# Expert matmuls on unsplit fp32 operands, in a kernel of two layers on eight cores

### Which function is being tuned?

```python
logits = jnp.einsum('bld,ed->ble', x, gate_weight)
expert_k = B * L * CAPACITY                                # 3072 of 32768 logits
kth_val = jnp.sort(logits.reshape(-1))[expert_k - 1]
mask = (logits >= kth_val).astype(x.dtype)
gates = logits * mask
h = jax.nn.gelu(jnp.einsum('bld,ehd->bleh', x, w1) + b1, approximate=True)   # 8 experts, 512 hidden
y = jnp.einsum('bleh,edh->blde', h, w2) + b2.T[None, None]
out = jnp.einsum('blde,ble->bld', y, gates)
```

### Which lines change?

Both expert weights are loaded from DRAM to SBUF as they are, in stage one, and stay there; the splits on GpSimd, the store of the parts and their reload are gone. A core's own activations are copied once (ScalarE) and not split, and the gelu writes fp32 that the second layer reads as it is. Every expert matmul is one fp32 instruction of the program on 512 columns, where three on fp32r stood. All eight copies of transposed expert outputs are on ScalarE; six were on VectorE, between counts. Between the counts of the search stand 1, 4, and then by turns 2 and 3 half slots, where it was 1, 4, and then 3 each. ScalarE weighs five experts' outputs ahead of slot 33, where it weighed four ahead of the last slot.

```diff
-            sp.dma_start(raw, w1_in).then_inc(raw_in[0], 16)
-            for n in range(2 * PIECES):
-                sp.wait_ge(w_split, 2 * n + 2)
-                sp.dma_start(split_dram[n // PIECES * 2:n // PIECES * 2 + 2, :, at_tile(n % PIECES, SPLIT)].rearrange("k p t -> p k t"),
-                             halves[:, n % 2, :, :].bitcast(F32)).then_inc(w_stored[n % 2], 16)
...
+            sp.dma_start(w1s, w1_in).then_inc(w1_loaded, 16)
+            sp.dma_start(w2s, w2_in).then_inc(w2_loaded, 16)
...
-                pool.tensor_copy(hi, src).then_inc(w_split, 1)
-                pool.wait_ge(w_split, 2 * n + 1)
-                pool.tensor_tensor(lo, src, hi.bitcast(F32), ALU.subtract).then_inc(w_split, 1)
...
-            def hidden_low_part(c):
-                pool.wait_ge(m_hi, c + 1)
-                pool.tensor_tensor(hl[:, c % 4, :], h32[:, c % 2, :], hh[:, c % 4, :].bitcast(F32), ALU.subtract).then_inc(m_lo, 1)
...
-                    act.activation(h32[:, i % 2, :], ps[:, 2 + i % 2, :], ACT.Gelu_apprx_tanh, bias=vec[:, V_B1 + i:V_B1 + i + 1]).then_inc(m_gelu, 1)
-                    act.wait_ge(m_gelu, i + 1)
                     if i >= 4:
                         act.wait_ge(m_w2, i - 3)
-                    act.activation(hh[:, i % 4, :], h32[:, i % 2, :], ACT.Copy).then_inc(m_hi, 1)
+                    act.activation(he[:, i % 4, :], ps[:, 2 + i % 2, :], ACT.Gelu_apprx_tanh, bias=vec[:, V_B1 + i:V_B1 + i + 1]).then_inc(m_gelu, 1)
...
-                if i >= 8 and (i - 8) % EC == 0 and (i - 8) // EC >= len(TURN_ROUNDS):
+                if i >= 8 and (i - 8) % EC == 0:
...
-                if i == SLOTS - 1:
+                if i == EARLY_SLOT:
                     act.wait_ge(gates_ready, 1)
                     gated_products(0, EARLY)
...
-            def turned_expert(e):
-                dve.wait_ge(m_turn, e + 1)
-                dve.tensor_copy(yT[:, e, :, :].rearrange("p n c -> p (n c)"), ps[:, (1, 6)[e % 2], :]).then_inc(m_yT, 1)
...
-                for i, (wt, xs) in enumerate(((w1h, xh), (w1h, xl), (w1l, xh))):
-                    mm = pe.matmul(ps[:, 2 + c % 2, :], wt[:, w], xs, start=(i == 0), stop=(i == 2))
-                mm.then_inc(m_w1, 1)
+                pe.matmul(ps[:, 2 + c % 2, :], w1s[:, c * P:(c + 1) * P], own_xT, start=True, stop=True).then_inc(m_w1, 1)
...
-                for i, (wt, hs) in enumerate(((w2h, hh), (w2l, hh), (w2h, hl))):
-                    if i == 2:
-                        pe.wait_ge(m_lo, c + 1)
-                    mm = pe.matmul(ps[:, 4 + e % 2, :], wt[:, w], hs[:, c % 4, :], start=(j == 0 and i == 0), stop=(j == EC - 1 and i == 2))
-                mm.then_inc(m_w2, 1)
+                pe.wait_ge(m_gelu, c + 1)
+                pe.matmul(ps[:, 4 + e % 2, :], w2s[:, c * P:(c + 1) * P], he[:, c % 4, :], start=(j == 0), stop=(j == EC - 1)).then_inc(m_w2, 1)
...
-                step = (1, 4, 3)[min(i, 2)]
+                step = (1, 4)[i] if i < 2 else 2 + i % 2
```

More of the change, by code:

```diff
@@ L48 @@
 SIGN = [1, -1, -1, 1, 1, 1, 1, 1]
-SPLIT = 512
-PIECES = CHUNKS * P // SPLIT
 ARENA = 42528
@@ L72 @@
 OWN_TURN = NT - 3
-WPIECES = 4
-RSTD_AT = 4
 FIRST_BANKS = (1, 2, 3, 4, 5, 6)
-EARLY = 4
-TURN_ROUNDS = (0, 3, 6, 8, 11, 14)
+EARLY = 5
+EARLY_SLOT = CHUNKS + 1
 SLOTS = CHUNKS + 5
@@ L127, in build @@
         ps = ctx.enter_context(nc.psum_tensor("ps", [P, 8, 512], F32))
-        split_dram = nc.dram_tensor("expert_weights_split", [4, P, CHUNKS * P], F32, kind="Internal").ap()
         x = sb("x", [P, BLK, C])
@@ L198, in build @@
         int_raw = hidden_buffer[:, 0:3 * HIDDEN].bitcast(I32)
-        raw = cut("raw", CHUNKS * P)
-        halves = cut("halves", 2 * 2 * SPLIT, ("p (a k t) -> p a k t", dict(a=2, k=2)), R32)
+        w1s = cut("w1s", CHUNKS * P)
+        w2s = cut("w2s", CHUNKS * P)
+        after_experts = used[0]
         lat = cut("lat", L_COLS)[0:32, :]
@@ L210, in build @@
         rot = cut("rot", 2 * 2 * T, ("p (a t) -> p a t", dict(a=2)))
[L211 to L215, removed]
+        xn4 = cut("xn4", TILE, ("p (j c) -> p j c", dict(j=TB)))
+        xT4 = cut("xT4", TILE)
+        used[0] = after_experts
         vx = cut("vx", 2 * TB * HEADS * SLOT, ("p (a n q i s) -> p a n q i s", dict(a=2, n=TB, q=HEADS // 2, i=2)))
@@ L222, in build @@
         oT = cut("oT", 2 * P)
-        xn4 = cut("xn4", TILE, ("p (j c) -> p j c", dict(j=TB)))
-        xT4 = cut("xT4", TILE)
         used[0] = 0
-        xh = cut("xh", MT, None, R32)
-        xl = cut("xl", MT, None, R32)
+        own_xT = cut("own_xT", MT)
         search_values = cut("search_values", 1024)
-        h32 = cut("h32", 2 * MT, ("p (a t) -> p a t", dict(a=2)))
-        hh = cut("hh", 4 * MT, ("p (a t) -> p a t", dict(a=4)), R32)
-        hl = cut("hl", 4 * MT, ("p (a t) -> p a t", dict(a=4)), R32)
+        he = cut("he", 4 * MT, ("p (a t) -> p a t", dict(a=4)))
         ye = cut("ye", 2 * MT, ("p (a t) -> p a t", dict(a=2)))
@@ L245, in build @@
         consts_in, weights_in, x_first_in, x_second_in, x_rest_in, latent_in = sem("consts_in"), sem("weights_in"), sem("x_first_in"), sem("x_second_in"), sem("x_rest_in"), sem("latent_in")
-        ints_in, raw_in = sem("ints_in"), [sem("expert_weights_1_in"), sem("expert_weights_2_in")]
+        ints_in, w1_loaded, w2_loaded = sem("ints_in"), sem("expert_weights_1_in"), sem("expert_weights_2_in")
         setup = sem("vector_setup_steps")
@@ L250, in build @@
         v_setup = sem("p3_v_zeros_and_ones")
-        w_split = sem("expert_weights_split_steps")
         axl_ready, wsteps = sem("p3_lo_ready"), sem("p3_weights_split_steps")
@@ L408, in build @@
         g_copied = sem("p4_logits_copied")
-        own_hi, own_lo = sem("p4_own_hi_ready"), sem("p4_own_lo_ready")
-        w_stored, w_in = [sem("expert_halves_stored0"), sem("expert_halves_stored1")], [[sem(f"{w}_piece{i}_in") for i in range(WPIECES)] for w in ("w1", "w2")]
+        own_copied = sem("p4_own_copied")
         s_steps, s_counted, gates_ready = sem("search_vector_steps"), sem("search_counted"), sem("gates_ready")
         s_parts, s_ones = sem("search_partition_counts"), sem("search_ones_ready")
-        m_w1, m_gelu, m_hi, m_lo, m_w2 = sem("p4_w1_done"), sem("p4_gelu_ready"), sem("p4_hidden_hi_ready"), sem("p4_hidden_lo_ready"), sem("p4_w2_done")
+        m_w1, m_gelu, m_w2 = sem("p4_w1_done"), sem("p4_gelu_ready"), sem("p4_w2_done")
         m_y, m_turn, m_yT, m_sum, m_weighed, m_added, stored = sem("p4_expert_out_ready"), sem("p4_expert_out_turned"), sem("p4_expert_outT_ready"), sem("p4_gated_sums"), sem("p4_gated_products"), sem("p4_gated_products_added"), sem("p4_out_stored")
@@ L465, in _ @@
             norm_rstd(pool, norms[0], 0, 0)
[L468 to L475, removed]
-                pool.tensor_copy(hi, src).then_inc(w_split, 1)
-                pool.wait_ge(w_split, 2 * n + 1)
-                pool.tensor_tensor(lo, src, hi.bitcast(F32), ALU.subtract).then_inc(w_split, 1)
             def phase1(s, par):
                 t = s - 1
-                if s == PIECES:
-                    split(s - 1)
                 if live(t):
@@ L494, in phase1 @@
                     norm_rstd(pool, norms[0], s + 1, 1 - par)
-                if 1 <= s < PIECES:
-                    split(s - 1)
                 if live(s + 1):
@@ L515, in phase2 @@
                     norm_rstd(pool, norms[2], 0, 0)
-                if s < PIECES:
-                    split(PIECES + s)
                 if s == 1:
@@ L574, in _ @@
             last_rstd(NT - 2)
[L575 to L578, removed]
+            last_rstd(NT - 1)
             for e in range(EXPERTS):
@@ L665, in turned_last, with copy_own @@
                 act.activation(xT4, ps[:, 0, :], ACT.Copy).then_inc(g_hi, 1)
-            def own_high_part():
+            def copy_own():
                 act.wait_ge(x4_turned, OWN_TURN + 1)
-                act.activation(xh, ps[:, 1, :], ACT.Copy).then_inc(own_hi, 1)
+                act.activation(own_xT, ps[:, 1, :], ACT.Copy).then_inc(own_copied, 1)
             def exp_first(k, pair):
@@ L700, in expert_slot @@
                     act.wait_ge(m_w1, i + 1)
-                    if i >= 2:
-                        act.wait_ge(m_lo, i - 1)
-                    act.activation(h32[:, i % 2, :], ps[:, 2 + i % 2, :], ACT.Gelu_apprx_tanh, bias=vec[:, V_B1 + i:V_B1 + i + 1]).then_inc(m_gelu, 1)
-                    act.wait_ge(m_gelu, i + 1)
                     if i >= 4:
                         act.wait_ge(m_w2, i - 3)
-                    act.activation(hh[:, i % 4, :], h32[:, i % 2, :], ACT.Copy).then_inc(m_hi, 1)
+                    act.activation(he[:, i % 4, :], ps[:, 2 + i % 2, :], ACT.Gelu_apprx_tanh, bias=vec[:, V_B1 + i:V_B1 + i + 1]).then_inc(m_gelu, 1)
                 if i >= 6 and (i - 6) % EC == 0:
@@ L713, in expert_slot @@
                     act.activation(ye[:, e % 2, :], ps[:, 4 + e % 2, :], ACT.Identity, bias=vec[:, V_B2 + e:V_B2 + e + 1]).then_inc(m_y, 1)
```

(35 more changed lines are left out.)

### Where does the old version spend its time?

One profiled execution on the slowest core, in us unless ns is written; L12 is line 12 of the kernel. 1 busy time (PEld: TensorE's weight loads), 2 busy tenths in 40 slices (PEclk: granted clock), 3 DMA queues, 4 the chain that ended last, 5 costly groups with the idle time before them and its releaser, 6 DMA issues.

```text
span 496.7 us, 9068 instructions; the slowest of 8 cores (485.3 to 496.7 us)
## 1 busy us (share of the span) xinstructions
PE 392.9 (79%) x3371; PEld 299.2 (60%) x3371; DVE 395.7 (80%) x912; ACT 262.3 (53%) x419; POOL 233.8 (47%) x235
## 2 busy tenths in 40 slices
PE   3879989647886868878888979888898768888771
PEld 2657777536775855556656667666665546656550
DVE  3489999888889765779789887869687756599987
ACT  3424454311333234757667766757676654467672
POOL 1234665435435152626346482826526504466563
PEclk9979999986999985989899998979899998799997
DMA  7901112521112179300000000000000000000000
GB/s 204 285 40 67 43 44 86 183 113 42 54 74 80 48 204 355 122 0 1 3 2 1 1 1 2 3 1 1 1 3 1 3 1 0 1 1 0 0 3 21
DMA packets 9979, 26.05 MB, mean 52 GB/s; under 512 B 816, under 2 KB 2352, under 8 KB 9680
## 3 DMA queue, kind: packets, MB, share of 16 engines
q1 hardware_dynamic: 9936, 25.48, 15.2%
HBM read 16.82 MB, written 8.65 MB: 51 GB/s over the span
## 4 chain that ended last, share of the span: by engine, by line
DVE 39%; PE 31%; issue 16%; POOL 6%; ACT 3%; DVEq 0%; POOLq 0%
PE ps L1388 7%; PE ps L1362 6%; PE ps L1340 5%; DVE probs_first L995 4%; DVE search_halves L1168 4%; DVE probs_second L1002 3%; PE ps L1351 3%; DVE rec L852 2%; DVE xn L355 2%; DVE sa L849 2%; DVE small L1181 2%; DVE small L1184 2%; POOL rstd L344 1%; PE ps L1446 1%; PE ps L1431 1%
## 5 line engine op out<-in xcount | busy, mean ns | idle before, releaser
L555 POOL TENSOR_TENSOR dense<-rot,dense 128x512 fp32r<-128x512 f32 x48 | 61.4, 1281 | 108.6 <-ACT dense L690 108.6
L676 ACT ACTIVATE probs_first<-probs_first 128x1024 f32<-128x1024 f32 x64 | 67.7, 1058 | 44.2 <-DVE probs_first L995 43.3
L995 DVE SCALAR_TENSOR_TENSOR probs_first<-ps,cst 128x1024 f32<-128x1024 f32 x64 | 76.3, 1217 | 10.0 <-PE ps L1362 9.7
L1362 PE MATMUL ps<-dense 32*128 32x512 f32 (+1 forms) x768 | 53.2, 379 | 18.1 <-DVE probs_first L995 10.1
L1002 DVE SCALAR_TENSOR_TENSOR probs_second<-ps,cst 128x1024 f32<-128x1024 f32 x32 | 39.2, 1225 | 28.9 <-PE ps L1362 27.9
L550 POOL TENSOR_TENSOR hl<-h,hh 128x512 fp32r<-128x512 f32 x32 | 41.0, 1284 | 28.0 <-ACT hh L707 27.7
L1362 PEld LDWEIGHTS ps<-dense 32*128 32x128 f32 x768 | 32.3, 191 | 32.5 <-issue 16.5
L682 ACT ACTIVATE probs_second<-probs_second 128x1024 f32<-128x1024 f32 x32 | 33.9, 1060 | 30.7 <-DVE probs_second L1002 30.7
L344 POOL TENSOR_TENSOR rstd<-vareps,minus_half 128x4 f32<-128x4 f32 x24 | 24.4, 1019 | 52.0 <-DVE vareps L332 51.8
L1388 PE MATMUL ps<-probs_first,vx 128*32 128x256 f32 x512 | 45.6, 431 | 0.8 <-ACT ot L773 0.8
L384 PE MATMUL ps<-cst,xn 128*128 128x128 f32 x96 | 16.3, 294 | 26.8 <-DVE xn L355 18.0
(11 more groups left out here) (186 smaller groups left out, 1071.4 us busy)
## 6 DMA issues: line engine op xcount, KB each, us to landing
expert_weights_split<-halves SPq DMA_DIRECT2D x16, 512.0 KB, 2.8
raw<-w_dram SPq DMA_DIRECT2D x2, 2048.0 KB, 11.1
w1h<-expert_weights_split SPq DMA_DIRECT2D x4, 512.0 KB, 12.1
w1l<-expert_weights_split SPq DMA_DIRECT2D x4, 512.0 KB, 14.0
w2h<-expert_weights_split SPq DMA_DIRECT2D x4, 512.0 KB, 13.5
w2l<-expert_weights_split SPq DMA_DIRECT2D x4, 512.0 KB, 15.3
cst<-consts_dram SPq DMA_DIRECT2D x1, 897.5 KB, 8.6
fh<-ints_dram SPq DMA_DIRECT2D x1, 576.0 KB, 16.8
```

The source lines that it names most:

```text
L555: pool.tensor_tensor(slots(r, LO), rot[:, r % 2, :], slots(r, HI).bitcast(F32), ALU.subtract).then_inc(a_lo, 1)
L676: act.activation(p, p, ACT.Exp, scale=12.0 ** -0.5).then_inc(a_p, 1)
L995: dve.scalar_tensor_tensor(probs_first[:, k % 2, 2 * pair:2 * pair + 2, :, :].rearrange("p q i t -> p (q i) t"), ps[:, 2 + 2 * pair:4 + 2 ...
L1362: mm = pe.matmul(dst(q), dense[rows, ring, kp, KEY + j, keys], dense[rows, ring, qp, at:at + 2, queries], start=(i == 0), stop=(i == 2))
```

### How fast was the old version?

| what | value |
|---|---|
| median of 3 runs | 499.68 us (496.09 to 500.24) |
| profiled execution, span of its slowest core (core 1) | 496.7 us; other cores 485.3 to 494.9 |
| TensorE matmul busy | 392.9 us (79%), 3371 instructions |
| VectorE busy | 395.7 us (80%), 912 |
| ScalarE busy | 262.3 us (53%), 419 |
| GpSimd busy | 233.8 us (47%), 235 |
| chain that ended last | VectorE 39%, TensorE 31%, issue 16%, GpSimd 6%, ScalarE 3% |
| DMA | 26.05 MB; HBM read 16.82 MB, written 8.65 MB |
| search, 437.7 to 484.3 us | VectorE 43.73 us busy, TensorE 37.37, ScalarE 33.56, GpSimd 30.54; granted clock 1.00 |
| after it, 484.3 to 493.5 us | VectorE 8.92 us busy, TensorE 1.98; granted clock 0.78 |

### What was expected?

It took VectorE to bound the loops before stage three, VectorE and TensorE together the experts' tail. Terms -9 +1 -3 +4.5 = -6.5 from 499.7 gave 493 us, 8 in 10 between 483 and 502.

### Did it help?

Change in run time: -4.7%.

The changed kernel takes 474.27 us (median of four runs, 474.01 to 474.56) where the kernel before took 498.02 (496.09 to 500.24): a ratio of 0.953, 95% interval 0.949 to 0.957. The forecast was 493. The profiled execution's span on its slowest core, again core 1, went from 496.7 to 472.2 us; as a mean of the eight cores it fell by 23.4 us.

A forecast was written before the change was run, and what follows sets the result against it.

The forecast's parts named there:

- Stages one and two: 11 us, cut to 9: Before stage three: removing sixteen GpSimd splits beside VectorE's normalisation and shift saves about 11 us, taken as 9.
- The parts that I listed: Stages one and two: about 1 us off each of five tiles, 2 off three, 0.4 off the shift in seven.
- the discount for TensorE's own work: Stages one and two: some savings would meet TensorE's own work, so about 11 us was lowered to 9.
- From the last attention to the search: +1: Last attention to search: slower expert matmuls +2.7 us, less 2 as GpSimd no longer stretches the last normalisations: +1.
- 2.7 us for slower matmuls: Last attention to search: some fifteen matmuls on the path, each 0.18 us slower (0.89 against 0.71): +2.7.
- 2 for the last normalisations: Last attention to search: 2 us saved as GpSimd no longer stretches VectorE's last normalisations.
- The search: -3: Search: becomes TensorE's; 42 matmuls at 0.89 us, with counts and transposes, 43 us against 46.6: -3.
- The tail: +4.5: After the last count: ten matmuls instead of two, then the last expert's closing steps, about 14 us against 9.2: +4.5.
- My 14 us: Tail: ten matmuls, 9 us, then the last expert's bias, transpose, copy and sum, about 14 us where 9.2 were.

### Why the prediction missed

**The main cause.** The change made the kernel faster by taking GpSimd's instructions away from beside VectorE's, not by its matmuls. With the sixteen weight splits put back on GpSimd alone, without the store and the reload of the parts, the changed kernel took 488.9 us instead of 474.3; with the same splits held back until VectorE's shift or normalisation beside them was done, 474.2. In the kernel before, leaving out the 32 subtractions of the hidden activations took 497.2 us down to 481.1; with 32 subtractions of the same size whose result nobody waits for it took 497.9, where the kernel before took 496.9 beside it. Each time VectorE's own records show it: four normalisations at 2.40 us beside a split and 1.11 without, the candidate update at 469 ns and 163.

The Trainium skill's page "SBUF — State Buffer" (Who interferes with whom) says that VectorE and GpSimd share a pair of SBUF ports, that an instruction which has it keeps it to its end while the other engine blocks, and that a VectorE instruction with at most one input in SBUF and outside the two-port modes is not touched. The traces agree: the updates with two inputs in SBUF went from 612 to 160 ns, the comparisons with one input in SBUF and a summed count stayed at 477, and in the kernel before the clips of stage three, which read one input from PSUM, took 1217 ns beside a GpSimd instruction and 1215 without one (362 and 150 of them on the eight cores). The same page says that DMA does not contend with a compute engine; stage three starts at 168.75 us in the changed kernel with the splits put back and no stores, at 168.84 in the kernel before, which has both.

**The account.** From the starts of instructions, in one profiled execution of each kernel, mean of the cores: stages one and two gave 13.7 us, all of it by the splits. From stage three to the end the kernel before takes 322.02 us. Without the subtractions it takes 305.56, so they are worth 16.5; with subtractions that nobody waits for it is back at 321.57. The changed kernel with the schedule of before takes 314.03 there: the unsplit matmuls, with what else came with them, took 8.5 back. The new schedule (half slots, copies, early products) gave 1.7 of that, 312.32. Together the gain is 23.4.

**Step by step.**

- *Stages one and two: 11 us, cut to 9.* Mechanism right, size too small: 13.7. The parts that I listed (1 us in five tiles, 2 in three, 0.4 of the shift in seven tiles) make 13.8 and not 11. That 13.8 lies so near to the measured gain is luck, as the parts are off both ways. Stage two with its eight tiles gave 13.4, where I took 11: a tile went from 7.50 to 6.13 us (starts of GpSimd's reciprocal root at 139.90 and 147.40 before, 131.84 and 137.97 after), 1.37 where I took 1, and the discount for TensorE's own work did not show there. The shift did fall from 0.57 to 0.16 us in the median, but gave only 0.3 in all: stage two's first normalisation starts at 86.0 us instead of 86.3 (mean of the cores), and VectorE's scan in stage one now waits 3.2 us for TensorE where it waited 0.4 (core 1).
- *From the last attention to the search: +1.* Wrong in sign: from the first expert matmul to the last normalisation it was 14.8 us and is 10.9. I took 2.7 us for slower matmuls and gave 2 for the last normalisations. With the old matmuls and without subtractions the stretch is 10.5; with subtractions that nobody waits for it is 14.0. So what ran beside VectorE was worth 3.5 us, and the changed matmuls, with the rest of the change, cost 0.5. The last eight normalisations took 6.04 us together and take 2.73, while VectorE's wait for GpSimd's reciprocal root ahead of the last four stayed at 0.90 and 0.96, so GpSimd's queue is not what delayed them. TensorE was not the limit of this stretch: its transposes waited 3.4 us for the normalisations (core 1). Behind those waits, from 427.2 to 432.0 us, its granted clock was 0.58, so mostly at the level of 1.2 GHz; in the same stretch after the change it is 1.00.
- *The search: -3.* That TensorE would limit it, with 43 us of work, was right: 43.04 busy of 44.40. The step that failed is the base. I set 42 matmuls against 46.6 us, a stretch that begins at 437.7, when the first counts with their five half slots were over. The first count starts at 432.0 on that core, and from there to the gates the search took 53.7. The gain is 9.2 us on average; my 43 us set against 53.7 would have given 10.7.
- *The tail: +4.5.* Right: 3.9. Ten matmuls do stand behind the last count. My 14 us was put against 9.2, two readings that start and end at other instructions; from the gates to VectorE's last sum it went from 7.96 to 10.56 us, and from there to the end from 3.10 to 4.41. The chain of the changed kernel there:

```profile
461.95 0.86 PE ps L1373 x2
...
463.77 1.56 ACT shares L722 x5
465.33 0.58 ACT ye L649
...
465.96 0.67 PE ps L1381 x4
...
468.35 0.46 POOL yout L523
```

  The last expert's bias on ScalarE (L649) stands behind five weighed products (L722) and starts 2.5 us after TensorE had ended its matmul at 462.81; the chain then ends on GpSimd's sum (L523).

That the change would be faster was forecast; that it would gain 24 us and not 6.5 was missed in three terms. In stages one and two the collision of GpSimd with VectorE was seen, but added up and discounted too low. At the last normalisations it was named and priced under what it cost, beside a price for slower matmuls that hardly came. In the search the new limit was reckoned well and set against a stretch that left out the first counts.

### What carries over to other kernels?

When a small VectorE instruction has a mean several times its minimum, look at what GpSimd does at that moment: the difference is a price that work off the critical path puts on the critical one, and moving that work by a microsecond can pay as much as removing it. Before removing work, reckon both engines over one stretch with the same first and last instruction. A change can also gain by what it takes along with it: here each matmul became slower.

### What was not expected of the hardware?

One normalisation of 128 columns, 0.33 us alone, took 4.92 at the longest in the kernel before. Its timeline shows it beside one subtraction and two zeroings of GpSimd that follow one another:

```profile
114.51 5.85 DVE L355 TENSOR_SCALAR xn<-x,moments,rstd 128x128 f32<-128x128 f32 x4 [1.12 <-POOL rstd L344]
...
115.11 1.28 POOL L478 TENSOR_TENSOR halves<-raw,halves 128x512 fp32r<-128x512 f32 x1
...
116.33 3.55 POOL L522 MEMSET vx<- 128x2048 f32 x2
```

and the changed kernel still has the zeroing:

```profile
110.03 3.55 POOL L470 MEMSET vx<- 128x2048 f32 x2
110.12 4.12 DVE L341 TENSOR_SCALAR xn<-x,moments,rstd 128x128 f32<-128x128 f32 x4 [1.12 <-POOL rstd L330]
```

VectorE did not get its turn at the border between two GpSimd instructions there: the one normalisation lasted as long as both zeroings, 3.54 of 3.55 us, and before the change it outlasted the subtraction as well.
